# Top-k thresholds of the first attention: counting by marks and TensorE, in two interleaved groups

**Trace summary.** One profiled execution on the slowest core, in us unless ns is written; L12 is line 12 of the kernel. 1 busy time (PEld: TensorE's weight loads), 2 busy tenths in 40 slices (PEclk: granted clock), 3 DMA queues, 4 the chain that ended last, 5 costly groups with the idle time before them and its releaser, 6 DMA issues.

```text
span 2008.4 us, 25918 instructions
## 1 busy us (share of the span) xinstructions
PE 1643.7 (82%) x8604; PEld 1122.8 (56%) x8660; DVE 1612.5 (80%) x3165; ACT 1115.9 (56%) x2048; POOL 804.2 (40%) x828
## 2 busy tenths in 40 slices
PE   5000056999997488999999789999999999987999
PEld 2000054676664365666666467777777777763554
DVE  4999985999999498888888777777777777867885
ACT  3888954977998221111111265565555655536786
POOL 0000002112312068565555575666566566663110
PEclk9555577999998799999999989999999999998999
DMA  4332203311332124222222522212122222230001
GB/s 182 127 125 105 84 1 116 130 49 30 113 111 84 66 84 133 69 69 63 60 68 60 181 77 56 77 44 76 56 64 59 68 53 53 53 123 4 22 28 38
DMA packets 73894, 153.42 MB, mean 76 GB/s; under 512 B 8224, under 2 KB 35104, under 8 KB 70560
## 3 DMA queue, kind: packets, MB, share of 16 engines
q1 hardware_dynamic: 69104, 143.56, 23.9%
q10 hardware_dynamic: 4656, 8.20, 1.1%
HBM read 104.53 MB, written 30.41 MB: 67 GB/s over the span
## 4 chain that ended last, share of the span: by engine, by line
PE 63%; DVE 25%; POOL 4%; ACT 3%; issue 3%; DMA 2%; SPq 0%; DVEq 0%; ACTq 0%; POOLq 0%
DVE junk L355 9%; PE ps L1573 5%; PE ps L1617 5%; PE ps L1260 4%; PE ps L1582 3%; PE ps L1642 3%; PE ps L1644 3%; PE ps L1643 3%; PE ps L865 3%; PE ps L1584 3%; PE ps L1583 3%; PE ps L894 3%; PE ps L876 2%; PE ps L514 2%; PE ps L562 2%
## 5 line engine op out<-in xcount | busy, mean ns | idle before, releaser
L1799 POOL TENSOR_SCALAR E<-E,ri 128x512 f32<-128x512 f32 x256 | 396.8, 1567 | 235.0 <-DVE ri L1725 235.0
L1659 ACT ACTIVATE TH<-ps 128x512 fp32r<-128x512 f32 x256 | 140.2, 601 | 159.4 <-PE ps L1573 159.4
L1666 ACT ACTIVATE E<-ps,nm 128x512 f32<-128x512 f32 x256 | 175.3, 691 | 78.7 <-DVE nm L1719 78.7
L1409 POOL TENSOR_TENSOR R<-R,R 128x512 f32<-128x512 f32 x128 | 164.3, 1306 | 135.9 <-DVE R L1359 135.9
L1713 DVE TENSOR_TENSOR TL<-ps,TH 128x512 fp32r<-128x512 f32 x256 | 165.4, 686 | 36.2 <-ACT TH L1659 31.9
L1719 DVE TENSOR_REDUCE nm<-ps 128x1 f32<-128x512 f32 x256 | 162.9, 681 | 29.6 <-PE ps L1617 29.6
L355 DVE TENSOR_SCALAR_CACHE_REDUCE junk<-SIM,mid 128x512 bf16<-128x512 f32 x273 | 184.1, 742 | 0.9
L1288 ACT ACTIVATE KH<-ps 128x512 fp32r<-128x512 f32 x64 | 38.2, 598 | 262.2 <-PE ps L1247 262.2
L128 POOL TENSOR_SCALAR bnve<-bnmv 128x4 f32<-128x4 f32 x10 | 5.1, 514 | 354.2 <-DVE bnmv L118 354.1
L1573 PE MATMUL ps<-CST,E 128*128 128x128 f32 x1024 | 136.3, 275 | 9.7 <-POOL E L1799 7.6
L688 DVE SCALAR_TENSOR_TENSOR U<-fTH,sc,ps 128x512 f32<-128x512 f32 x128 | 95.4, 746 | 52.7 <-PE ps L876 30.7
(11 more groups left out here) (233 smaller groups left out, 4783.8 us busy)
## 6 DMA issues: line engine op xcount, KB each, us to landing
wr<-in_wff SPq DMA_DIRECT2D x24, 1024.0 KB, 4.8
aw<-in_wff SPq DMA_DIRECT2D x48, 512.0 KB, 4.2
scratch<-QS SPq DMA_DIRECT2D x128, 128.0 KB, 2.4
QR<-scratch SPq DMA_DIRECT2D x64, 256.0 KB, 3.8
KS<-KP SPq DMA_DIRECT2D x64, 256.0 KB, 3.8
wscr<-awb SPq DMA_DIRECT2D x24, 256.0 KB, 2.3
X<-in_x ACTq DMA_DIRECT2D x4, 1024.0 KB, 22.4
WQ<-in_wqt SPq DMA_DIRECT2D x16, 256.0 KB, 3.0
```

What stands on the lines that cost most here:

```text
L1409: e.tensor_tensor(Q.r1[:, z, c, :], Q.r1[:, z, c, :], Q.r2[:, y, c, :], ALU.add).then_inc(S_["radd"].sem, 1)
L1659: e.activation(A.th[:, n % 2, :, 128 * i:128 * i + 128], PS[4 + x % 2][:].rearrange("p (c n) -> p c n", c=4), ACT.Copy).then_inc(S_["th2"] ...
L1666: e.activation(A.e[:, x % EB, :], PS[x % 4][:], ACT.Exp, bias=A.nm[:, c], accum_out=A.sm[:, c]).then_inc(S_["exp"].sem, 1)
L1799: e.tensor_scalar(A.e[:, z, :], A.e[:, z, :], A.ri[:, x % 8:x % 8 + 1], None, ALU.mult).then_inc(S_["pl"].sem, 1)
```

**Starting point.**

| | us |
|---|---|
| median of 3 runs (2008.2 to 2010.64) | 2010.04 |
| the profiled execution | 2010.23 |
| its span on the core | 2008.4 |
| VectorE busy over the whole span | 1612.5 |
| ScalarE busy over the whole span | 1115.9 |
| TensorE (matmul) busy over the whole span | 1643.7 |

**Task.**

```
k = int(512 * 0.3)                                    # 153
sim = einsum('bhnd,bhmd->bnm', Q, K) / (sqrt(32) * 4) # 4 batches of 512 x 512
threshold = top_k(sim, k)[0][:, :, -1:]               # the k-th largest of each row
A = sigmoid(sim) * (sim >= threshold)
A = (A + swapaxes(A, -1, -2)) * 0.5
x = x + tanh(g[0]) * ((1 - gamma) * layernorm(x) + gamma * A)
```

**Modification.** VectorE and ScalarE no longer add anything up. Each writes its compare's result for every value, in bf16, into `marks`: VectorE 1 where the value is below `mid` (5 tiles of 8), ScalarE the sign (3 of 8). TensorE adds the marks: 32 matmuls with the identity as the weights and 8 tiles x 16 columns moving, all into one PSUM tile of 128 columns, after one matmul with a constant `less` that holds the target count. VectorE then reduces the 16 columns of each tile to one number (`cnt`), whose sign tells where `lo` moves.

The 16 tiles are split into two groups of two batches. An "event" is one round of one group; `EVENTS` has 52: four of group 0 alone, then group 1 and group 0 in turn, then the last four of group 1. VectorE and ScalarE mark one group while TensorE counts the other. The scale-and-sign work on the weights is spread over events 16 to 50, two pieces in three events. The statistics of the second group, the row statistics of x, and parts of the final steps of the first two batches (`LATE`, from event 48) are put between events. The row factors go to GpSimd. Sigmoid takes the place of tanh plus 1. The context is loaded in four quarters, x from SyncE's queue in turn with the first weight pieces.

```diff
+LEAD = 4
+ND = 5
+        self.marks = M.tile([128, NT, S], BF16, "marks")
+        self.less = M.tile([128, 8, 16], BF16, "less")
+def events():
+    for i in range(LEAD):
+        yield 0, i
+    for i in range(BISECT):
+        yield 1, i
+        if i + LEAD < BISECT:
+            yield 0, i + LEAD
+EVENTS = list(events())
+LATE = len(EVENTS) - LEAD
+def weights_made(k):
+    return min(NW, 2 + k) if k < 16 else min(3 * NW, NW + (2 * (k - 15) + 2) // 3)
 def front_sync(e, w, K):
-    e.dma_start(F.ctxt[:], K.ctxT.rearrange("b p n -> p b n")).then_inc(S_["d_ctx"].sem, 16)
+    for b in range(4):
+        e.dma_start(F.ctxt[:, b], K.ctxT[b]).then_inc(S_[f"d_ctx{b}"].sem, 16)
+    for b in range(4):
+        if b < 3:
+            ring(b)
+        e.dma_start(K.X[:, 4 * b:4 * b + 4], xin[:, 4 * b:4 * b + 4]).then_inc(S_[f"d_x{b}"].sem, 16)
...
 def front_tensor(e, w, K):
...
+            if i == 1 and b < 3:
+                products(b + 1)
+    for k, (g, it) in enumerate(EVENTS):
...
+        w.wait_ge(S_[f"md{g}"], it + 1)
+        e.matmul(PS[7 - g][:, 0:128], K.identb[:], F.less[:].rearrange("p t c -> p (t c)"), start=True, stop=False)
+        w.wait_ge(S_[f"ma{g}"], it + 1)
+        for c in range(32):
+            m = e.matmul(PS[7 - g][:, 0:128], K.identb[:], F.marks[:, 8 * g:8 * g + 8, 16 * c:16 * c + 16], start=False, stop=c == 31)
+        m.then_inc(S_[f"total{g}"].sem, 1)
+        if k == LATE + 1:
+            symmetric(range(0, 3))
+        elif k == LATE + 2:
+            symmetric(range(3, 6))
+    symmetric(range(6, NT))
 def front_scalar(e, w, K):
...
+    for k, (g, it) in enumerate(EVENTS):
+        for t in range(8 * g + ND, 8 * g + 8):
+            w.wait_ge(S_[f"mid{g}"], it + 1)
+            m = e.activation(F.marks[:, t, :], F.sim[:, t, :], ACT.Sign, bias=F.mid[:, t:t + 1], scale=-1.0)
+        m.then_inc(S_[f"ma{g}"].sem, 1)
+        if k == 0:
+            keep(3)
+            for t in range(12, 16):
+                similarity(t)
+        while n < weights_made(k):
+            weight(n)
+            n += 1
+        late = k - LATE
+        if late in (0, 1):
+            sigmoid(late)
+        elif late == 2:
+            back(0)
+            sigmoid(2)
+        elif late == 3:
+            back(1)
+    back(2)
+    sigmoid(3)
+    back(3)
 def front_vector(e, w, dc, K):
...
+    def mark(g, it):
+        w.wait_ge(S_[f"mid{g}"], it + 1)
+        for t in range(8 * g, 8 * g + ND):
+            m = e.tensor_scalar(F.marks[:, t, :], F.sim[:, t, :], F.mid[:, t:t + 1], None, ALU.is_lt)
+        m.then_inc(S_[f"md{g}"].sem, 1)
+    def halve(g, it):
+        c = slice(8 * g, 8 * g + 8)
+        w.wait_ge(S_[f"total{g}"], it + 1)
+        dc.inc(e.tensor_reduce(F.cnt[:, c], PS[7 - g][:, 0:128].rearrange("p (t c) -> p t c", t=8), AX, ALU.add))
+        w.wait_ge(dc.sem, dc.n)
+        dc.inc(e.scalar_tensor_tensor(F.cb[:, c], F.cnt[:, c], 0.0, F.wi[:, it, c], ALU.is_le, ALU.mult))
+        w.wait_ge(dc.sem, dc.n)
+        dc.inc(e.tensor_tensor(F.lo[:, c], F.lo[:, c], F.cb[:, c], ALU.add))
...
+    for t in range(8):
+        spread(t)
+    bounds(0)
+    held = None
+    for k, (g, it) in enumerate(EVENTS):
+        mark(g, it)
+        if held and held[0] != g:
+            halve(*held)
+            held = None
+        late = k - LATE
+        if k == 0:
+            halves(0)
...
+            for t in range(8, 12):
+                spread(t)
+        elif k == 1:
+            for t in range(12, 16):
+                spread(t)
+        elif k == 2:
+            bounds(1)
+            halves(1)
+        elif k == 3:
+            rows(0)
+        elif k in (5, 7, 9):
+            rows((k - 3) // 2)
...
+        elif late in (0, 1):
+            kept(late)
+        elif late == 3:
+            back(0)
+        held = g, it
+        if k + 1 == len(EVENTS) or EVENTS[k + 1][0] == g:
+            halve(g, it)
+            held = None
+    kept(2)
+    back(1)
+    kept(3)
+    back(2)
     back(3)
```

More of the change, by code:

```diff
@@ L257, in front_scalar, with keep @@
     e.dma_start(K.gts[:], K.gates).then_inc(S_["d_gts"].sem, 16)
[L258 to L263, removed]
+    def keep(b):
         for j, dst in ((0, F.qt), (1, F.kt)):
@@ L277, in front_scalar, with similarity @@
[L277 to L296, removed]
+    def similarity(t):
+        w.wait_ge(S_["sim"], t + 1)
+        e.activation(F.sim[:, t, :], PS[2 + t % 4][:], ACT.Copy).then_inc(S_["sime"].sem, 1)
@@ new lines, in weight @@
+    def weight(k):
+        if k < NW:
+            w.wait_ge(S_[f"d_wf{k % 3}"], 16 * (k // 3 + 1))
+            e.activation(F.ring[k % 3][:], F.ring[k % 3][:], ACT.Abs, accum_out=F.wsum[:, k:k + 1]).then_inc(S_["wabs"].sem, 1)
+            return
+        k -= NW
+        if k == 0 or k % 2 and k < 2 * NW - 1:
+            i = (k + 1) // 2
+            w.wait_ge(S_[f"d_wf{i % 3}"], 16 * (4 + i // 3 + 1))
+            w.wait_ge(S_["winv"], 1)
+            w.wait_ge(S_["const"], 3)
+            e.activation(F.ring[i % 3][:], F.ring[i % 3][:], ACT.Identity, bias=K.magic[:], scale=F.winv[:, i // 4:i // 4 + 1]).then_inc(S_["wsc"].sem, 1)
+        else:
+            i = k // 2 - 1 if k < 2 * NW - 1 else NW - 1
+            w.wait_ge(S_["wsc"], i + 1)
+            r = F.ring[i % 3][:]
+            e.activation(wtile(K, i), r.rearrange("p (a n) -> p a n", a=4) if i >= 8 else r, ACT.Sign, bias=K.nmagic[:]).then_inc(S_["wq"].sem, 1)
@@ L324, in front_vector, with spread @@
             dc.inc(e.tensor_scalar(K.HR[:, k, 128 * j:128 * j + 128], K.CST[:, 128:256], sgn, None, ALU.mult))
[L325 to L332, removed]
+    def spread(t):
         w.wait_ge(S_["sime"], t + 1)
@@ new lines, in bounds, with halves @@
+        w.wait_ge(dc.sem, dc.n)
+        dc.inc(e.scalar_tensor_tensor(F.lo[:, c], F.sd[:, c], -0.66, F.smv[:, c, 0], ALU.mult, ALU.add))
+        dc.inc(e.tensor_scalar(F.wi[:, 0, c], F.sd[:, c], 1.105, None, ALU.mult))
+        w.wait_ge(dc.sem, dc.n)
+        e.tensor_tensor(F.mid[:, c], F.lo[:, c], F.wi[:, 0, c], ALU.add).then_inc(S_[f"mid{g}"].sem, 1)
+    def halves(g):
+        c = slice(8 * g, 8 * g + 8)
+        for it in range(1, BISECT):
+            dc.inc(e.tensor_scalar(F.wi[:, it, c], F.sd[:, c], 1.105 * 0.5 ** it, None, ALU.mult))
@@ L375, in back, with kept @@
+    def kept(b):
+        w.wait_ge(dc.sem, dc.n)
+        for t in range(4 * b, 4 * b + 4):
+            w.wait_ge(S_["th"], t + 1)
+            w.wait_ge(S_["sym"], 4 * (b - 1))
+            e.scalar_tensor_tensor(F.a2[:, t % 8, :], F.sim[:, t, :], F.lo[:, t:t + 1], F.th[:, t % 4, :], ALU.is_ge, ALU.mult).then_inc(S_["a2"].sem, 1)
     def back(b):
@@ L379, in back, with rows @@
             e.scalar_tensor_tensor(K.X[:, t, :], PS[t % 4][:], K.cc[:, 1:2], K.X[:, t, :], ALU.mult, ALU.add).then_inc(S_["x1"].sem, 1)
-    for b in range(4):
-        c = slice(4 * b, 4 * b + 4)
+    def rows(b):
         w.wait_ge(S_[f"d_x{b}"], 16)
```

179 lines of the change are left out of this document (92 added, 87 removed).

**Forecast.** VectorE's counting (199.8 of 204 us busy) was taken to bound the search, no engine the finish. 29.5 + 32.5 + 29.9 + 15.4 + 101.1 + 31.3 + 18.7 = 258.4 against 308.6: 2010.2 less 50.2 is 1960.0 us, range 1950 to 1986.

**Outcome.** Change in run time: -2.4%.

The changed kernel takes **1964.2 us** (median of 4 runs, 1957.8 to 1964.7) against 2010.3 for the kernel before on the same chip (2008.2 to 2013.2): ratio 0.976, interval 0.974 to 0.979. The profiled execution took 1964.1, span 1962.3 (before: 2010.2 and 2008.4). Forecast were 1960.0 and a range of 1950 to 1986.

The account below looks back on a forecast made before the run.

Parts of the forecast that it names:

- events 0 to 3: One group's rounds in series at the start of the search: 12.8, 6.7, 7.9 and 5.1, together 32.5 us.
- events 4 to 10: First turns of both groups: VectorE at 2.9 us an event plus three times 3.2 of row statistics, 29.9 us.
- events 16 to 47: Middle of the search: ScalarE sets the pace at 3.18 us an event against VectorE's 2.9, 101.1 us for 32 events.
- events 48 to 51: Last events, in series again with finishing steps between them: 9.0, 8.1, 5.0 and 9.2, together 31.3 us.
- The start: Stage start to first midpoint: 48.2 us falls to 29.5 through earlier context quarters and eight tiles needed instead of 16.
- the products' price: In the start, four passes of the next batch's products ahead of tiles 2 and 3, at 0.75 us each.
- rival B: A count takes twice as long, from TensorE's 1.2 GHz clock or scattered reads: +20 us, so 1980; chance 0.26.
- the two ends 0.34 and 0.43: Range for a VectorE mark's step around 0.385 us; the ends move the total by -3 or +4 us.
- The count: TensorE's 32 matmuls an event at 0.056 us each: 2.0 us with its tail at full clock.
- rival D: Scattered 16-column reads cost much more than double; at four times, a count takes 7 us, total above 2100; chance 0.04.
- rival E: Finishing steps between events 48 and 51 delay the search, or early quarters land late: up to 15 back, 1975; chance 0.05.
- The later stages: Everything behind the stage's end, 308.6 us in the kernel before: the change moves nothing there.

Follow-up runs that it names:

- experiment 7: The kernel before with only the changed order of loads (context in quarters, first weights and x in turn behind them, all from SyncE): 2002.9 us against 2006.4.
- Experiment 1: The changed kernel with 420 unread multiplications added in TensorE's idle gaps behind the counts of events 0 to 3, 5, 7, 9 and 48: 1958.3 us.
- experiment 2: The changed kernel without the two groups in turn, all 26 events of one group and then all 26 of the other: 2116.5 us.
- experiment 3: The changed kernel whose VectorE marks also write their sum, which nothing reads: 2019.3 us in one run.
- experiment 6: The changed kernel with 6 of 8 marks of an event on VectorE instead of 5: 1976.1 us in one run.
- experiment 4: The changed kernel with the context in one 1 MB load instead of four quarters, still ahead of x: 1965.8 us.
- experiment 5: The changed kernel with every finishing step of batches 0 and 1 behind the last event instead of between events 48 to 51: 1968.1 us in one run.
- experiment 9: The first combined faster version with event 1's marks ahead of ScalarE's late copies, two batch 3 products behind count 1, and 16 more unread multiplications: 1941.6 us.
- experiment 10: The second combined faster version without any of its unread multiplications on TensorE: 1945.2 us.
- experiment 11: The changed kernel itself, run again on the same chip as the combined faster versions: 1961.7 us.
- experiment 8: The changed kernel with reordered early work, unread multiplications in TensorE's gaps, some 6-mark events on VectorE and finishing steps moved earlier: 1943.1 us.

**Why the prediction was right, and where it was off.**

The mechanism was right and so were its sizes, nearly everywhere:

| step | forecast | measured |
|---|---|---|
| first midpoint | 29.5 | 27.8 |
| events 0 to 3 | 32.5 | 35.0 |
| events 4 to 10 | 29.9 | 31.1 |
| events 11 to 15 | 15.4 | 15.9 |
| events 16 to 47 | 101.1 | 99.7 |
| events 48 to 51 | 31.3 | 32.8 |
| tail | 18.7 | 18.9 |
| end of stage | 258.4 | 261.2 |

**The start** came 1.7 earlier although the quarter of the context landed at 6.0 instead of 5.1. The term that was too high is the products' price: from the earlier trace rows 0.75 us a pass was taken, an average over slow and fast passes, while in this execution TensorE ran at 0.43 from the second group on. In other executions it did not: in the traces with this same start the first marks come at 27.5 to 30.3, so being early here is in part luck. The working also took 4.8 us as the most that 1 MB takes to land; that is the median of the ring loads, and the context's 1 MB took 11.15. It did no harm: no engine waits for x or the first weights.

**Events 0 to 3** are the largest error, +2.5. Event 0 took 14.2 instead of 12.8: its eight passes for batch 3 took 5.34 us, part of them at the low clock, behind a gap of 3.49, where eight such passes took 3.70 in experiment 7. Event 1 took 8.1 instead of 6.7, with a count of 3.59 instead of 2.0. Counts 2 and 3 were as slow, but hid behind VectorE's bounds and statistics (7.5 and 5.2 us against 7.9 and 5.1). Events 4 to 10 are 1.2 over, though the clock cost 2.6 there. The prediction had rival B for all this, two to four us in the serial events and six in events 4 to 15, but as part of an all-or-nothing case. In the runs the clock was low or mixed where TensorE's gaps were 3 to 6 us, turns or not, and full where they were at most 1.3 us. Experiment 1 prices the low clock at 4.3 us in events 1 to 11. The Trainium skill, "TensorE: Matmul & The Clock Gate", A second HAM failure mode, tells of a clock that swings when TensorE idles briefly between groups. The trace has such a swing in events 4 to 11 (counts from 1.95 to 3.62), but behind gaps of 3.5 to 4.3 us, and none in events 12 to 48, where gaps of up to 1.3 us left it at 1.00.

**Events 16 to 47** are as worked out (but 32 x 3.18 is 101.8, not 101.1): ScalarE without idle time, a mark's step 0.61 to 0.62 instead of 0.63, 3.13 instead of 3.18. VectorE's mark steps 0.40 against 0.385, halving 0.93 against 0.96, so 2.91 an event where 2.9 was said; the two ends 0.34 and 0.43 held it. That the search would not shrink (204 us before, 210 forecast, 214 measured) was right, and experiments 2, 3 and 6 show why: the turns are needed to keep an event at 3.1, and a little more work on VectorE sets a slower pace. More work on ScalarE was not tried; that it sets the pace now is read from its missing idle time.

**The count** has the price worked out from eight matmuls: 32 in 1.95 us at a mean of 219 ns are (1.95-0.22)/31 = 0.056 a step. The pieces of 16 columns cost nothing extra: 44 multiplications over contiguous constants in experiment 1 took 2.62, 0.056 each too. So rival D is out. The Trainium skill's figure of about 81 ns (same page, Back-to-back issue gap), by which the sum would have been 4 us higher, does not agree with the 56 ns of this trace.

**Events 48 to 51** are 1.5 over, nearly all of it in event 50 (6.4 instead of 5.0). Symmetric sums stood ahead of its count until 229.96, 1.4 us after its marks, a collision that the sum left out and rival E named. Event 51 came right (9.3 for 9.2) by luck: ScalarE's marks were 2.3 us late instead of 4.2, and symmetric sums held the count until 239.46, another 2.3, for which the sum had nothing. Event 49's slow count was hidden. **The later stages** lost 1.3 of the 47.4, inside the 1696 to 1705 that the same code took from execution to execution; "nothing moves there" holds for the code, not to the microsecond.

What stays open: what makes TensorE's first passes slow for some 2 us longer in one execution than in the next, and whether that is its clock, and which part of the later stages scatters.

**What to carry to other kernels.**

When the bound of a stage is spread over an engine that computes a sum beside its elementwise result, look for an engine at rest that can add: here the compare fell from 0.67 to 0.40 us and TensorE took 0.056 us per 128 columns. This ring of three engines paid only with a second independent group in turn (6.8 us an event alone, at the lower clock, 3.1 in turn), and then the load must be balanced anew over the engines, since here ScalarE, with three of eight marks beside the weight steps, became the bound. Look for the remaining gain at the ends of the stage, in what stands in a queue ahead of the first and last links, and in the clock of an engine that waits there.

**What the runs showed of the hardware.**

- The granted clock stayed at 1.00 over 101 us in which TensorE, with counts of 1.95 us, was idle for at most 1.3 us at a time. It was at 0.50 in experiment 2, where gaps of 3.1 us stood between counts of 3.62, and at 0.68 to 0.79, a mix of both levels, in the changed kernel's stretches with gaps of 3 to 6 us. Work with unread results in those gaps raised it to 0.94 to 1.00 and shortened the counts from 3.6 to 1.95 us.
- TensorE's first passes do not speed up at a fixed place: the first product always took 3.4 to 3.75 us for four passes, the next group of four 1.98 in some executions (the changed kernel, experiments 3, 4, 5, 9, 10, 11) and 3.78 in others (1, 2, 6, 8), for the same instructions up to there. The factor is that of the two clock levels, but the granted clock reads 1.00 over both.
- A compare of 512 f32 columns with a per-row scalar, written as bf16, steps 0.40 us; with its sum, 0.67. The means of one, 0.48 and 0.74, contain start and end. On ScalarE the sum costs less: a Sign steps 0.71 with it (before) and 0.61 without.
- 1 MB of context took 11.15 us to land beside x's loads from another queue and 7.9 ahead of them (experiment 4); its first quarter ahead of them 4.4.
